# A graph kernel of four message-passing layers: query and rule answers made in the second convolution and kept as a table, and the squares of the first stage read one place later

### Which function is being tuned?

```python
h = jnp.maximum(_layernorm(x, axis=-1), 0.0)
x = x + _L0_gnn_ref(h, edge_index, W1, b1, W2, b2)          # two convolutions
h = jnp.maximum(_layernorm(x, axis=-1), 0.0)
# second layer, on h
x_src = h[src]
q = h[dst] @ Wq_w + Wq_bias
rel_emb = W_r.mean(axis=-1)[edge_type]
key_base = x_src @ Wk1 + rel_emb @ Wk2 + Wk_bias
key_rule = rule_emb[rule_ids] @ Wk3
score_base = jnp.einsum('eo,eo->e', q, key_base)
score_rule = jnp.einsum('eo,ro->er', q, key_rule)           # 4 rules
scores = (score_base[:, None] + score_rule) * scale
attn = softmax of scores over the edges of one dst; mean over the rules
msg = x_src @ W_r[edge_type]
```

### What does the change do?

The second convolution now has four more steps on each chunk, three and four turns behind its own: TensorE turns `h_next`, ScalarE copies it out, TensorE multiplies it by the query and rule weights (the query's bias put in by `add_row`), and ScalarE copies the answers (D + RULES columns a row, 64 + 4) to a tile that SyncE stores in a new table `asked_of`. ScalarE, TensorE and SyncE walk this stage with the helpers `part` and `lagged`, which were in `weighted` and are moved out unchanged. `carry` computes and scatters the same answers for segments that cross partitions. The scores stage loads `asked_of` in place of `h1`, spreads the D + RULES columns, copies the spread tile by ScalarE to `query`, and has no turning, no products and no bias add for the targets; its finish is one chunk behind in place of two. In the first stage the two `bn_stats` of a chunk are taken in the middle of the turn two chunks later, in place of at the end of the turn one chunk later. One more row (the query's bias) is cut into parts in `node_links`.

```diff
+    asked_of = dram("asked_of", (EP + 1, D + RULES))
...
                     def middle(c):
-                        pass
+                        if not (isinstance(c.half, int) and c.half == 0):
+                            seen(at(c.half - 1, c.k))
...
-                    def finish(c):
+                    def seen(c):
                         ready(dve, z_ready, c)
                         for j in range(2):
                             last = dve.bn_stats(node_stats[:, bass.ds(2 * c.index + j, 1), :].rearrange("p o s -> p (o s)"),
                                                 z[c.k][:, j * 512:(j + 1) * 512])
                         last.then_inc(z_seen[c.k], 1)
-                    skewed(dve, st, CH, front, middle, back, finish)
-
-
-
-
-
+                    skewed(dve, st, CH, front, middle, back, lambda c: None)
+                    seen(at(CH // 2 - 1, 1))
+                    seen(at(CH // 2, 0))
...
+                    def store_asks(c):
+                        ready(sp, asks_ready, c)
+                        sp.dma_start(edge_cols(rows(asked_of), c), asks[c.k][:, :, :]).then_inc(asks_out[c.k], 16)
...
+                    def turn(half, k):
+                        part(early, half, k, 0)
+                        part(late, half, k, 3)
+                        part(store_asks, half, k, 5)
...
+                    def turned_out(c):
+                        ready(act, d_turned, c)
+                        free(act, q_made, c)
+                        nc.scalar.activation(hdt[c.k][:, :], td_ps[:, :], ACT.Copy).then_inc(dt_ready[c.k], 1)
+
+                    def ask(c):
+                        ready(act, q_made, c)
+                        free(act, asks_out, c, 16)
+                        nc.scalar.activation(asks[c.k][:, :, 0:D], q_ps[:, :].rearrange("p (t d) -> p t d", d=D), ACT.Copy)
+                        nc.scalar.activation(asks[c.k][:, :, D:D + RULES],
+                                             r_ps[:, 0:T * RULES].rearrange("p (t r) -> p t r", r=RULES),
+                                             ACT.Copy).then_inc(asks_ready[c.k], 1)
+
+                    def turn(half, k):
+                        part(product, half, k, 0)
+                        if isinstance(half, int) and 2 * half + k in (CH, CH + 1):
+                            next_norm(at(half - 1, k))
+                        part(turned_out, half, k, 3)
+                        part(ask, half, k, 4)
...
+                    def turn_next(c):
+                        ready(pe, u_ready, c)
+                        ready_prev(pe, dt_ready, c)
+                        for j in range(T // 2):
+                            last = nc.tensor.transpose(td_ps[:, j * P:(j + 1) * P],
+                                                       h_next[c.k][:, 2 * j:2 * j + 2, :].rearrange("p t d -> p (t d)"),
+                                                       ident[:, :])
+                        last.then_inc(d_turned[c.k], 1)
+
+                    def query(c):
+                        ready(pe, dt_ready, c)
+                        ready_prev(pe, asks_ready, c)
+                        add_row(q_ps[:, :], ADD_BQ, first=True)
+                        for j in range(T // 2):
+                            w = hdt[c.k][:, j * P:(j + 1) * P]
+                            nc.tensor.matmul(q_ps[:, j * P:(j + 1) * P], w, wblock[:, WQ, :], start=False, stop=True,
+                                             skip_group_check=True)
+                            last = nc.tensor.matmul(r_ps[:, j * 2 * RULES:(j + 1) * 2 * RULES], w, wrule[:, :],
+                                                    start=True, stop=True)
+                        last.then_inc(q_made[c.k], 1)
+
+                    def turn(half, k):
+                        part(turn_rows, half, k, 0)
+                        part(product, half, k, 0)
+                        part(turn_next, half, k, 3)
+                        part(query, half, k, 4)
...
                         free(dve, u_out, c, 16)
+                        if not first:
+                            free(dve, d_turned, c)
...
+                        pool.wait_ge(made, 2)
+                        scatter_valid(pool, asked_of, lead_idx[:, :], asks[:, :]).then_inc(put, 16)
+                    pool.wait_ge(put, 48 if more == "scaled" else 16)
 
...
+                        nc.tensor.matmul(m_ps[:, 0:D], lead_t[:, :], wblock[0:D, WQ, 0:D], start=True, stop=True)
+                        nc.tensor.matmul(m_ps[:, D:D + RULES], lead_t[:, :], wrule[0:D, 0:RULES],
+                                         start=True, stop=True).then_inc(lead_made, 1)
...
+                        st.link(dve.tensor_copy(turn[:, 0:D], work[:, 0:D]))
+                        t = turner()
+                        st.link(dve.tensor_copy(lead_t[:, :], t[0:D, 0:P]))
+                        dve.sem_inc(lead_turned, 1)
+                        dve.wait_ge(lead_made, 1)
+                        st.link(dve.tensor_tensor(asks[:, 0:D], m_ps[:, 0:D], row[:, BQ, :], ALU.add))
+                        st.link(dve.tensor_copy(asks[:, D:D + RULES], m_ps[:, D:D + RULES]))
+                        dve.sem_inc(made, 1)
...
-                        sp.dma_start(sums[c.k][:, :, :], behind_cols(rows(h1), c)).then_inc(x_in[c.k], 16)
+                        sp.dma_start(sums[c.k][:, :, :], behind_cols(rows(asked_of), c)).then_inc(x_in[c.k], 16)
...
                         ready(act, parted, c)
-                        nc.scalar.activation(hst[c.k][0:D, :], ts_ps[0:D, :], ACT.Copy)
-                        nc.scalar.activation(hdt[c.k][:, :], td_ps[:, :], ACT.Copy).then_inc(ht_ready[c.k], 1)
+                        nc.scalar.activation(hst[c.k][0:D, :], ts_ps[0:D, :], ACT.Copy).then_inc(ht_ready[c.k], 1)
+                        free(act, kq_used, c)
+                        ready(act, b_ready, c)
+                        nc.scalar.activation(query[c.k][:, :, :], b[c.k][:, :, :], ACT.Copy).then_inc(q_kept[c.k], 1)
 
                     def results(c):
 
                         ready(act, kq_made, c)
-                        free(act, kq_used, c)
-                        nc.scalar.activation(key[c.k][:, :, :], k_ps[:, :].rearrange("p (t d) -> p t d", d=D), ACT.Copy)
-                        nc.scalar.activation(query[c.k][:, :, :], q_ps[:, :].rearrange("p (t d) -> p t d", d=D), ACT.Copy)
-                        nc.scalar.activation(rule[c.k][:, :, :],
-                                             r_ps[:, 0:T * RULES].rearrange("p (t r) -> p t r", r=RULES),
+                        nc.scalar.activation(key[c.k][:, :, :], k_ps[:, :].rearrange("p (t d) -> p t d", d=D),
                                              ACT.Copy).then_inc(kq_ready[c.k], 1)
 
...
-                        for j in range(T // 2):
-                            last = nc.tensor.transpose(td_ps[:, j * P:(j + 1) * P],
-                                                       b[c.k][:, 2 * j:2 * j + 2, :].rearrange("p t d -> p (t d)"),
-                                                       ident[:, :])
...
-                        for j in range(T // 2):
-                            w = hdt[c.k][:, j * P:(j + 1) * P]
-                            nc.tensor.matmul(q_ps[:, j * P:(j + 1) * P], w, wblock[:, WQ, :], start=True, stop=True)
-                            last = nc.tensor.matmul(r_ps[:, j * 2 * RULES:(j + 1) * 2 * RULES], w, wrule[:, :],
-                                                    start=True, stop=True)
+                            last = nc.tensor.matmul(k_ps[:, t * D:(t + 1) * D], hst[c.k][:, t * P:(t + 1) * P],
+                                                    wkey[:, :], start=True, stop=True)
...
-                    st.link(dve.tensor_copy(b[1][:, 0, :], seed[:, :]))
+                    st.link(dve.tensor_copy(b[1][:, 0, :], seed_asks[:, :]))
...
-                        st.link(dve.tensor_tensor(tl[:, :, :], sums[c.k][:, :, :], bc(cur[c.k][:, LAST, :], T), ALU.mult))
+                        st.link(dve.tensor_tensor(tl[:, :, :], sums[c.k][:, :, :],
+                                                  cur[c.k][:, LAST, :, None].broadcast_to([P, T, D + RULES]), ALU.mult))
                         dve.sem_inc(g_used[c.k], 1)
                         dve.sem_inc(x_used[c.k], 1)
+                        dve.sem_inc(h_ready[c.k], 1)
+                        free(dve, q_kept, c)
                         broadcast_back(dve, st, b, tl, cur[c.k], c)
-                        dve.sem_inc(h_ready[c.k], 1)
+                        dve.sem_inc(b_ready[c.k], 1)
...
                     def finish(c):
                         ready(dve, kq_ready, c)
-                        q, r = query[c.k][:, :, :], rule[c.k][:, :, :]
-                        st.link(dve.tensor_tensor(q, q, rb(BQ, T), ALU.add))
-                        st.link(dve.tensor_tensor(q, q, key[c.k][:, :, :], ALU.mult))
-                        st.link(dve.reduce_sum(base[:, :], q, AX.X))
```

(128 more changed lines are left out.)

3 lines of the change are left out of this document (removed).

### What does the profiler show before the change?

The page is one execution under the profiler, slowest core; times in us unless marked ns, Lnnn a source line. Parts: engine busy times, 40 slices in busy tenths (PEclk is TensorE's granted clock), DMA queues, the critical chain, the costliest instruction groups (busy, mean ns, idle before and its releaser), DMA issues. The chain is left out here.

```text
span 5962.5 us, 83046 instructions
## 1 busy us (share of the span) xinstructions
PE 3576.0 (60%) x20253; PEld 2893.9 (49%) x20253; DVE 4538.0 (76%) x9881; ACT 2129.5 (36%) x5553; POOL 3189.2 (53%) x3170
## 2 busy tenths in 40 slices
PE   6505554543222199996454888885999964444442
PEld 3202222322222199996111777674899963444442
DVE  9868886886788677787775788885676758888886
ACT  0003333443222144442565344443333324444443
POOL 7514446775777555551001444442565537777776
PEclk9856665555555589897565799897777876666655
DMA  2116653333666554441343556653999954443442
GB/s 55 41 38 188 188 175 90 100 103 89 86 98 98 80 96 93 88 93 39 113 139 116 96 111 110 111 111 66 187 208 205 207 154 112 111 108 108 108 108 66
DMA packets 519843, 669.14 MB, mean 112 GB/s; under 512 B 236610, under 2 KB 255521, under 8 KB 519758
## 3 DMA queue, kind: packets, MB, share of 16 engines
q1 hardware_dynamic: 414070, 567.45, 29.0%
q0 software_dynamic: 100992, 99.78, 20.7%
q10 hardware_dynamic: 4696, 1.07, 0.1%
HBM read 375.19 MB, written 296.99 MB: 113 GB/s over the span
## 5 line engine op out<-in xcount | busy, mean ns | idle before, releaser
L810 POOL DMA_INDIRECT ra_g<-x,last_i x392 | 376.2, 960 | 418.8 <-DVEq L2421 308.5
L810 POOL DMA_INDIRECT rb_g<-sum2a,last_i x392 | 399.7, 1020 | 280.4 <-DVEq L2421 153.0
L810 POOL DMA_INDIRECT a_g<-h,last_i x392 | 386.4, 986 | 287.2 <-DVEq L1816 176.7
L1857 PE MATMUL rb_m_ps<-wrel,rb_by_rel 128*128 128x64 f32 x3136 | 456.4, 320 | 42.6 <-DVEq L2441 42.6
L1857 PEld LDWEIGHTS rb_m_ps<-wrel,rb_by_rel 128*128 128x128 f32 x3136 | 452.1, 235 | 47.3 <-DVEq L2441 47.3
L821 POOL DMA_INDIRECT out<-a_y,out_i x392 | 402.2, 1026 | 135.9 <-issue 118.5
L810 POOL DMA_INDIRECT ca_g<-x_info,src_i x392 | 388.5, 991 | 159.7 <-issue 119.3
L810 POOL DMA_INDIRECT cb_g<-sum0a,last_i x392 | 401.4, 1024 | 131.8 <-issue 128.8
L810 POOL DMA_INDIRECT a_g<-sum2b,last_i x392 | 395.5, 1009 | 119.5 <-issue 119.5
L1857 PE MATMUL a_m_ps<-wrel,a_by_rel 128*128 128x64 f32 x3136 | 398.9, 293 | 0.0
L1857 PEld LDWEIGHTS a_m_ps<-wrel,a_by_rel 128*128 128x128 f32 x3136 | 393.4, 209 | 0.0
(11 more groups left out here) (625 smaller groups left out, 10511.2 us busy)
## 6 DMA issues: line engine op xcount, KB each, us to landing
x_info<-nf_x SPq DMA_DIRECT2D x48, 528.0 KB, 2.7
z_nodes<-nf_z SPq DMA_DIRECT2D x49, 512.0 KB, 3.1
rb_nz<-z_nodes SPq DMA_DIRECT2D x49, 512.0 KB, 10.4
nf_x<-in_x SPq DMA_DIRECT2D x48, 512.0 KB, 4.6
rb_nx<-in_x SPq DMA_DIRECT2D x48, 512.0 KB, 6.7
out<-rb_ny SPq DMA_DIRECT2D x48, 512.0 KB, 5.3
state<-a_s SPq DMA_DIRECT2D x49, 264.0 KB, 3.7
sum0a<-ca_s SPq DMA_DIRECT2D x49, 256.0 KB, 2.5
```

The costliest lines, as they stand in the source:

```text
L810: return pool.indirect_dma_start(out=tile, out_offset=None, in_=dram_t, in_offset=bass.IndirectOffsetOnAxis(ap=idx, axis=0))
L1857: last = nc.tensor.matmul(m_ps[:, t * D:(t + 1) * D], by_rel[:, rr, t * P:(t + 1) * P], wrel[:, which, rr, :], start=(rr == 0), stop=(rr = ...
```

### How fast was the old version?

| | |
|---|---|
| time, median of 3 (lowest to highest) | 5964.02 us (5959.38 to 5967.57) |
| profiled execution: its own time, its span | 5964.16 us, 5962.5 us |
| busy over the span | PE 60%, DVE 76%, ACT 36%, POOL 53% |
| nf_ gathers, first and last start | 419.9 and 884.9 us |
| cb_ gathers (392), first and last start | 1469.6 and 1998.8 us |
| the same, POOL busy, and idle before them | 401.4 us, 131.8 us, of which "issue" 128.8 |
| a_ gathers of the scores stage, first and last start | 2054.0 and 2723.1 us |

### Did it help?

Run time went up by 2.4%.

The changed kernel took 6103.0 us (median of 4, 6099.87 to 6111.16) beside 5961.7 us for the kernel before, measured together: a ratio of 1.024, 95% interval 1.0222 to 1.0257. It is 2.4% slower, where 5973 us was forecast, with a range up to 6012.

A forecast was written before the change was run, and what follows sets the result against it. VectorE was taken to set the turn in the first stage and be nearly always occupied in the scores stage, GpSimd to pace the second convolution. Terms of -50, +18 and +41 us summed to +9 us: 5973 us, range 5938 to 6012.

The forecast's parts named there:

- The step that failed: Scores stage: TensorE loses its target products, so VectorE's 24 us of waits for TensorE were taken off.
- The order term: Scores stage: finish waits for ScalarE's key copy behind two others, +1.26 us a turn; with wider tiles +65 us.
- The first stage: Statistics reads move into VectorE's idle time before the variance, 1.0 us off a turn: -50 us in 49 turns.
- The second convolution: GpSimd sets the pace, added work finds idle engines; drain, store contention, longer carry and setup cost +18 us.
- The first term: First stage: statistics reads moved into VectorE's idle time, -50 us.
- the second: Second convolution with carry and setup: late steps' drain, contention, longer carry and setup, +18 us.
- the third: Scores stage: +65 us for order and wider tiles, less 24 us of waits for TensorE: +41 us.

### Why was the prediction wrong?

**The main cause of the outcome is TensorE's clock in the scores stage.** The change took 20 of 108 matmuls a turn out of that stage, and with the rest TensorE stayed at 1.2 GHz: a mean granted clock of 0.53 of full speed where it was 0.88, and the 64 relation products of a turn (source rows times relation weights) in 13.86 us where 7.34 had done. What was left for TensorE takes 18.7 us a turn at that level. Short spells of the higher level bring the mean turn to 17.5 us, where the kernel before, with more work for TensorE, turned in 13.9 (both from the first write of the scores to the last, over 48). Over 48 turns that is 173 us, about the 169 by which the stage grew. Putting transposes and products of the removed shapes back as dead work, whose results nobody reads, took the clock to 0.75 and the kernel from 6103 to 6022 us. With this stage alone put back as it was before the change, the kernel took 5928 us.

**The step that failed** is the one that booked TensorE's lighter load as relief. It took VectorE's 24 us of waits for TensorE off the sum, as if TensorE's remaining instructions kept their lengths. They did not: an unchanged relation product went from 293 to 410 ns on average when the change altered the work around it and the clock fell. The waits for TensorE went to 120 us, not to zero.

Unbroken work did not bring the higher level back. By the profile, which models where a matmul ends, TensorE of the changed kernel was busy for all of the 600 us from 2100 to 2700, at a clock of 0.53. From 2072 to 2124 us it was at half clock throughout:

```profile
2072.00:2124.00 52.00, 52.00 (x247) 52.00 (x247) 33.39 (x65) 15.09 (x19) 29.61 (x31) 0.50 0.60 79
```

Where the changed kernel's clock does rise, it does not last:

```profile
2442.95 1.91 PE L1885 MATMUL a_ts_ps<-ident,a_hs 128*128 128x128 f32 x8
2444.66 1.96 PE L1895 MATMUL a_k_ps<-wkey,a_hst 72*128 72x64 f32 x16
2446.46 9.91 PE L1961 MATMUL a_m_ps<-wrel,a_by_rel 128*128 128x64 f32 x53
```

The key products ran fast there (1.96 us; 3.52 at the lower level), and the relation products behind them fell back, with no pause of TensorE between (64 of them took 12.26 us). Such a spell comes in about one turn of three. With the removed transposes and query products in their places, the same relation products ran at 2.4 GHz for whole turns. In that run TensorE also waited ten times some 2 us for a copy of ScalarE's and was at 1.2 GHz behind each wait, so the clock came back only in part. The Trainium skill, in the part on the HAM clock gate of "TensorE: Matmul & The Clock Gate", says that "the default state is throttled, and activity releases the throttle"; the trace agrees on the two levels. It does not agree that activity as such is enough: 52 us of unbroken work brought no release, and here the measurement decides. Which of the removed instructions held the clock up, the transposes or the query products, was not tried, and why the clock goes by them stays open.

**The order term had the length of the wait right, and was wrong in that it was taken to add up.** It was forecast that the finish of a chunk would wait for ScalarE's three copies and start about 2.2 us after VectorE's relations; it started 2.31 us after them, 103.8 us in 45 turns. But while TensorE sets the turn, this wait costs little: with ScalarE's key and query copies moved ahead of its wait for the relations it shrank from 119.3 to 10.5 us (over the whole stage), the wait for the transposes grew from 132.9 to 208.0, and the kernel gained only 26 us. With the clock held up by dead work as well, the same edit gained 123 us (6022 to 5899). So the order is the second fault. It also keeps the clock down: with dead work alone the clock reached 0.75, with the early copies too 0.88. The two together account for the loss: with both mended the kernel takes 5899 us, 1.0% under the kernel before.

**The first stage was right.** A gain of 50 us was forecast from moving the statistics reads of a chunk (its two `bn_stats`; the squares are made and read where they were) into the time in which VectorE waited for the squares. The idle time there fell from 52.7 to 2.2 us and the stage from 501.2 to 447.9 us.

**The second convolution was put too low.** Drain, carry, setup and contention were put at 18 us. With the scores stage left as before, setup took 1.7 us more (first gather of the first stage at 421.6, not 419.9) and the second convolution with its carry 24.0 us more, so 26 us. Of it 11 us lie between the first and the last gather of the convolution (540.4 us for 529.2). In the changed kernel's own profile that stretch was 21 us longer (550.5 us), where the four other kernels with the new convolution had 540.2 to 541.5, so this part varies by some 10 us between executions.

**The sum.** Forecast: -50, +18 and +41, in all +9 us. Measured in the changed kernel's profile: -53, +34 (setup and the second convolution) and +169, and -13 in the other stages, in all +137. The first term held within 3 us; the second was about half of what was measured, 16 us short; the third missed by 128 us, as it had left the clock out. The range, up to 6012 us, had no case in which TensorE's instructions change their length.

### What carries over to other kernels?

Before taking work off TensorE, ask at which clock its remaining work still fits the turn: here it was 12.0 us with the extra work at 2.4 GHz and 18.7 us without it at 1.2 GHz, in a turn that had taken 13.9. When removing matmuls makes a stage slower, compare the mean length of one unchanged matmul (293 to 410 ns here) and the granted clock before looking at orders and waits. And when two engines are near the limit, try remedies together as well as apart: apart they gave 81 and 26 us here, together 204.

### What did the runs show that was not expected?

The clock stayed at half for 52 us while the profile had TensorE busy all the time. Where it rose in the rows shown here, it rose in the 128-column transposes or in the key products behind them, not in the relation products. Dead work on the limiting engine made the kernel faster by 1.3%. The stages behind the scores stage, with no edit in them, were 15 us shorter in sum in the changed kernel (-3.4, -11.2 and -0.2). With the scores stage put back as before they were 13 us shorter as well, so this comes with the rest of the change; no run explains it.
